# A graph attention kernel: one tile in 32, not one in 40, stored row by row by ScalarE and SyncE

## The edit

The loop body stores five tiles by rows instead of four, always the last tile of every eighth unit, and each needs a `held` buffer of its own. ScalarE sends 72 of the 128 rows, nine in each of eight units; SyncE sends 56, fourteen in each of four pairs. With a tile every four pairs, every pair of SyncE now holds rows, and a pair with `stage` or `fetch` holds them too.

```diff
 BODY = 40
-SINGLE = (0, 10, 20, 30)
+SINGLE = (0, 8, 16, 24, 32)
 FIRST_SINGLE = 2
 SINGLE_UNITS = [BODY * b + first for b in range(NCH // BODY) for i, first in enumerate(SINGLE) if len(SINGLE) * b + i >= FIRST_SINGLE]
-BY_ACT, BY_SP = 80, 48
-ACT_ROWS = 8
-SP_ROWS = 12
+BY_ACT, BY_SP = 72, 56
+ACT_ROWS = 9
+SP_ROWS = 14
 STAGE, FETCH, SP_FROM = 6, 7, 9
 ACT_FROM = 13
```

## The computation

```python
qkv = x @ qkv_w + qkv_b                      # q, k: 4 heads x 8, v: 4 heads x 16
s, t = src, dst
qe = q[s] * D ** -0.5 + (edge_attr @ q_rpe_w + q_rpe_b)
ke = k[t] + (edge_attr @ k_rpe_w + k_rpe_b)
ve = v[t] + (edge_attr @ v_rpe_w + v_rpe_b)
compat = einsum('ehd,ehd->eh', qe, ke)
m = segment_max(compat, s)
ex = exp(compat - m[s])
attn = ex / (segment_sum(ex, s)[s] + 1e-16)
out = segment_sum(ve * attn, s)
return layernorm(x + out)
```

## Baseline

| | us |
|---|---|
| median of three runs | 4699.67 (4697.15 to 4704.51) |
| the profiled execution | 4702.94 |
| its span | 4700.9 |
| GpSimd busy | 3465.5 (74%) |
| VectorE busy | 4034.0 (86%) |
| TensorE matmul busy | 3885.3 (83%) |
| ScalarE busy | 2807.3 (60%) |
| stored by rows: ScalarE, SyncE | 6200 and 3784 transfers |

### One profiled run, no edit

The page is one execution under the profiler, slowest core; times in us unless marked ns, Lnnn a source line. Parts: engine busy times, 40 slices in busy tenths (PEclk is TensorE's granted clock), DMA queues, the critical chain, the costliest instruction groups (busy, mean ns, idle before and its releaser), DMA issues. The chain is left out here.

```text
span 4700.9 us, 112490 instructions
## 1 busy us (share of the span) xinstructions
PE 3885.3 (83%) x18923; PEld 3543.9 (75%) x18923; DVE 4034.0 (86%) x18201; ACT 2807.3 (60%) x5386; POOL 3465.5 (74%) x3587
## 2 busy tenths in 40 slices
PE   7888878887888888888888888888889889659987
PEld 6887777787787777777787777877878778647665
DVE  7898889898898988888888888888989889659997
ACT  3666556665566666666666566665666566425566
POOL 1677777777777777777777777777777777747877
PEclk6555555555555555555555555555555555579999
DMA  7554555555454555555555455555555554779996
GB/s 197 156 143 138 127 137 138 127 149 133 137 136 130 144 135 128 138 136 135 136 128 144 135 134 139 130 137 136 135 137 138 135 131 137 139 266 377 357 335 236
DMA packets 360007, 752.82 MB, mean 160 GB/s; under 512 B 180494, under 2 KB 238827, under 8 KB 346087
## 3 DMA queue, kind: packets, MB, share of 16 engines
q1 hardware_dynamic: 225793, 391.01, 34.8%
q0 software_dynamic: 121024, 351.52, 21.8%
q10 hardware_dynamic: 12400, 2.60, 0.5%
HBM read 552.85 MB, written 187.79 MB: 158 GB/s over the span
## 5 line engine op out<-in xcount | busy, mean ns | idle before, releaser
L818 POOL DMA_INDIRECT rec_dram<-recs,place_i x3145 | 3027.4, 963 | 982.9 <-issue 936.9
L1007 PE MATMUL ps_feat<-w_in,edge_in 83*128 83x128 f32 x6464 | 1592.5, 428 | 143.0 <-ACT recs L1033 102.2
L989 PE MATMUL ps_look<-free_rec,lo_hotT 128*128 128x98 f32 x6464 | 1610.1, 431 | 3.8 <-ACT lo_hotT L1055 3.8
L1007 PEld LDWEIGHTS ps_feat<-w_in,edge_in 83*128 83x128 f32 x6464 | 1472.9, 333 | 157.4 <-issue 118.5
L860 DVE SCALAR_TENSOR_TENSOR matches<-ids_b,digit,ps_const 128x128 bf16<-128x128 int16 (+3 forms) x3232 | 1570.7, 541 | 10.7 <-issue 9.6
L989 PEld LDWEIGHTS ps_look<-free_rec,lo_hotT 128*128 128x128 f32 x6464 | 1474.2, 333 | 4.0 <-ACT lo_hotT L1055 4.0
L979 PE MATMUL ps_cnt<-hi_hot,lo_hot 128*128 128x98 bf16 x3232 | 415.2, 280 | 461.9 <-ACT free_rec L1106 316.7
L979 PEld LDWEIGHTS ps_cnt<-hi_hot,lo_hot 128*128 128x128 bf16 x3232 | 274.3, 133 | 644.5 <-ACT free_rec L1106 453.3
L870 DVE CUSTOM_DVE_ANT_0 picked<-hi_hot,ps_look 128x98 f32<-128x98 bf16 x3232 | 630.3, 251 | 143.9 <-issue 134.6
L1060 ACT ACTIVATE edge_in<-ids_b,minus_p 64x1024 f32<-64x1024 int16 x404 | 463.9, 1148 | 431.3 <-issue 424.6
L1033 ACT ACTIVATE recs<-ps_feat 128x512 f32<-128x512 f32 x808 | 482.1, 597 | 256.7 <-DMA rec_dram<-recs,place_i 154.8
(11 more groups left out here) (220 smaller groups left out, 2922.6 us busy)
## 6 DMA issues: line engine op xcount, KB each, us to landing
ids_b<-id_dram SPq DMA_DIRECT2D x404, 768.0 KB
rec_dram<-held ACTq DMA_DIRECT2D x6200, 0.4 KB
rec_dram<-held SPq DMA_DIRECT2D x3784, 0.4 KB
rec_dram<-recs,place_i POOLq DMA_INDIRECT x3145
edge_in<-in_attr SPq DMA_DIRECT2D x404, 72.0 KB
w_in<-kv_dram SPq DMA_DIRECT2D x404, 24.0 KB
qx_dram<-qx SPq DMA_DIRECT2D x7, 679.0 KB
kv_dram<-kvt SPq DMA_DIRECT2D x14, 336.0 KB, 3.7
```

The source lines that it names most:

```text
L818: pool.indirect_dma_start(rec_dram[:, :], bass.IndirectOffsetOnAxis(place_i[j][:, m:m + 1], 0), recs[j][:, m, 0:ROW], None).then_inc(scatt ...
L989: last = nc.tensor.matmul(ps_look[j % NS][:, m, 0:NB], lo_hotT[jp % 2][:, edges_of(j, m)], free_rec[j % 2][:, :], start=True, stop=True)
L1007: last = nc.tensor.matmul(ps_feat[j % 2][:, m, :], edge_in[jp][0:K_ROWS, tile], w_in[jp][0:K_ROWS, :], start=True, stop=True)
```

## A guess before measuring

ScalarE was to take the pace from GpSimd: 10.30 us a pair against 9.93, 404 x 0.37 = +150 us on the kernel before, a little taken off for slack stalls; 4830 us predicted, range 4672 to 4900 us.

## Timing with the edit

The edit cost 24.3% of the run time.

The changed kernel takes 5844.16 us (median) against 4701.4 us, a ratio of 1.243 (95% interval 1.241 to 1.245): 1143 us more. One of its four runs fell in a slower state, at 6380.16 us, and is left out of the ratio.

The account below looks back on a forecast made before the run.

Parts of the forecast that it names:

- The 25 us saved on GpSimd: GpSimd's queue: 98 tiles by rows in place of 78, so 20 indirect stores fewer at 1.275 us each, 25.5 us.
- the price of loading nine row numbers: ScalarE's queue: ninth row with its part of the load about 0.32 us a unit, 0.64 us a pair.
- 9.09 + 0.64 = 9.73: ScalarE's pair of units in us: 9.09 undisturbed before, plus 0.64 for the ninth row and its part of the load.
- 10.30: ScalarE's pair in us: 9.73 plus 0.57 for stalls every four pairs, 0.37 more than GpSimd's 9.93.
- its fourteen a pair: SyncE's queue: four pairs with longer rows, a stall and staging make 42.5 us against GpSimd's new 39.5; can't keep up.
- the stalls of the row transfers: Queue stalls once for each stored tile, most of 0.46 us a pair; now every four pairs, not five: 0.57 us.
- The rival: Stalls are slack: waits a later GpSimd landing would have caused anyway; GpSimd keeps the pace, 4674 us; faster by over 0.2%: 0.25.

## Afterwards

### Why the prediction had the side right and the size wrong

The prediction said 4830 us with a range up to 4900; the kernel took 5844 us against 4701. The side was right, the size was some nine times too small (forecast +129 us, measured +1143 us).

**What held.** GpSimd set the pace before, ScalarE's queue was nearly as full, and the change moved the pace from the one to the other. After the change GpSimd idles 2122 us ahead of its indirect stores (983 before), and ScalarE no longer waits for them to land. The 25 us saved on GpSimd never show.

**The step that failed: the price of loading nine row numbers.** Before it sends its rows of a unit, ScalarE reads their places, one int32 number for each row, from `offset_row` in SBUF into registers with one load instruction; SyncE does the same for its rows of a pair of units. The prediction gave a ninth row with its share of this load 0.32 us a unit, of which 0.29 us were the row, so the load had next to nothing. The row itself measured 0.36 us. But the load went from a median of 0.84 us for eight numbers to 2.29 us for nine. It had been treated as a cost that grows with the count, and where the load would start was never looked at. Nine numbers are 36 bytes, so three loads of four start off a multiple of 16 bytes; those take 2.3 us, the fourth about 1.0 us. SyncE's loads, 56 bytes apart, went from 1.19 us for twelve numbers to 1.4 to 1.7 us and 2.9 to 3.6 us by turns for fourteen.

**The main cause, shown.** With the same rows and counts, and only the start of every load moved to a multiple of 16 bytes, the changed kernel took 5148.7 us: the misaligned loads cost 695 of the 1143 us. It may be a little more, as the fetch that spreads the numbers holds SyncE's queue 1.15 us longer for each stored tile. Aligning ScalarE's alone gave 5365.8 us, 478 us less, and aligning SyncE's on top another 217 us. The reverse shows it too: the kernel before, with nothing changed but its offset row moved by four bytes, took 5463 us (one run) in place of 4702, its load of eight numbers 2.10 us in place of 0.84.

The sum closes by ScalarE's time for a pair of units. Where nothing disturbed it, a pair took 9.09 us before and, after, 12.47 us with two slow loads and 11.69 us with one. Over 1000 to 4000 us, 234 pairs passed after and 304 before, so 12.82 and 9.87 us each; 404 x 2.95 = 1192 us, close to the 1143 measured (in the first 29 units ScalarE sends no rows).

**The rest, some 450 us, was foreseen in kind and undersized.** With aligned loads ScalarE's undisturbed pair was 10.38 us (2021.28 - 2010.90), where the prediction had 9.09 + 0.64 = 9.73: a load of nine costs 1.06 us even when aligned, 0.22 us over one of eight, and the row 0.36 us, so 2 x 0.58 = 1.16 us a pair and not 0.64. With stalls and waits it was 3000 / 272 = 11.03 us, where the prediction had 10.30; most of that miss, 0.65 of 0.73 us, is in the undisturbed pair. Against the 9.87 us before it is 1.16 us more, and 404 x 1.16 = 469 us is close to the 447 measured. ScalarE's idle time grew by about as much just where its third row and the load stand: by 0.60 us ahead of `edge_in` and 0.63 us ahead of `digit`. So, by this sum, ScalarE's own queue is enough to hold the kernel at that time. SyncE's queue, too, cannot keep up with more rows, as the prediction said of its fourteen a pair: with 64 rows by each engine, which gives SyncE sixteen, with all loads aligned and ScalarE's work in a unit as before, the kernel still took 5092.6 us, and ScalarE's record copies waited 432.6 us in 3000 for SyncE's staging. Staging one pair earlier there gave 5189.1 us: that wait shrank to 331.6 us and one for the edges' loads (144.2 us) appeared, which fits a full queue and not a merely late one. What SyncE's fourteen rows alone would cost, and what the stalls of the row transfers cost, stays open; every run that took rows from one engine gave them to the other.

**The rival.** The prediction's other way was that all stalls are slack and GpSimd keeps the pace at 4674 us. It never came into play: even the mildest form tried, 64 and 64 rows, lies 391 us above the kernel before.

### What to carry to other kernels

Before changing how many numbers a queue loads into registers at a time, check where each load starts: with chunks of nine int32 three starts of four lie off a multiple of 16 bytes, with chunks of fourteen every second one, and padding each chunk's start to such a multiple brought the short load back here. When two engines are almost equally full, price everything that a change adds to the second one, including sequencer work that the busy shares leave out (ScalarE showed 60% busy before, and one row more in each unit made its queue the limit). If a queue is full, issuing one of its items earlier can just move the wait to another item, as it did here.

### What the runs showed of the hardware that was not expected

A load of int32 numbers from SBUF into registers of ScalarE or SyncE took, with its start on a multiple of 16 bytes, 0.84 us for 8 numbers and 1.06 for 9 (ScalarE), 1.19 for 12, 1.61 for 14 and 1.41 for 16 (SyncE), each the median of a run. Fourteen take longer than sixteen. It would fit if full groups of four were read together and each number left over cost 0.22 us (0.84 + 0.22 = 1.06, and 1.19 + 2 x 0.22 = 1.63), but that wasn't tested by itself. Four bytes off, the load took 2.10 us for 8 and 2.99 us for 12, some 0.25 us for each number; eight bytes off, single loads of 14 took 2.9 or 3.6 us, 0.21 or 0.26 us for each.

The Trainium skill, page "Runtime: NRT & Kernel Launch", section "Instruction fetch mechanics", puts a TENSOR_LOAD, on that page a load of registers from HBM, at about 200 ns a register even in bulk. The loads here read SBUF: the misaligned ones lie near that figure (0.21 to 0.26 us each), the aligned ones are shorter, 0.84 us / 8 = 0.10 us each, so for them the measurement decides.
